# Compact values and 16-column products in a six-head attention

## The edit

The values are kept compactly as `v2`, 96 columns per tile of keys, with no zeros and no clearing. Each product streams the 16 columns of its head into that head's 16 output columns; a head's two tiles of keys add up there. The matmuls keep their number and their weights. The buffer `area_c` shrinks to what its later users need.

```diff
-        area_c = sb("area_c", [P, max(NT * H2 * (F2 + D2), 4 * H3 * P + B * C)])
+        area_c = sb("area_c", [P, 4 * H3 * P + B * C])
...
-        vexp = tiled(area_c[:, 0:NT * H2 * (F2 + D2)])
+        v2 = tiled(area_c[:, 0:NT * F2])
...
                 for k in range(4):
                     hd, nt = 2 * j + k // 2, k % 2
-                    m = mm(ps[:, 6 + u % 2, 0:F2], p2T[:, p % 3, tile(k)],
-                           vexp[:, u // TPB * TPB + nt, hd * F2:(hd + 1) * F2],
-                           start=(j == 0 and k == 0), stop=(j == 2 and k == 3))
+                    m = mm(ps[:, 6 + u % 2, hd * D2:(hd + 1) * D2], p2T[:, p % 3, tile(k)],
+                           v2[:, u // TPB * TPB + nt, hd * D2:(hd + 1) * D2],
+                           start=(j == 0 and k == 0), stop=(nt == 1), skip_group_check=True)
                 m.then_inc(s["av"], 1)
...
-            g.memset(vexp[:, :, :], 0.0)
             g.memset(ce_parts[:, :, :], 0.0).then_inc(s["zeros_ready"], 1)
...
-                v.tensor_copy(vexp[:, 4 * h:4 * h + 4, :].rearrange("p t (h c) -> p t h c", h=H2)[:, :, :, 0:D2],
-                              ps[:, bank, :].rearrange("p (t c) -> p t c", t=4)[:, :, 0:F2].rearrange(
-                                  "p t (h d) -> p t h d", h=H2)).then_inc(s["v_ready"], 1)
+                v.tensor_copy(v2[:, 4 * h:4 * h + 4, :], tiled(ps[:, bank, :], 4)[:, :, 0:F2]).then_inc(s["v_ready"], 1)
```

## What the kernel has to compute

```python
proj = jnp.einsum('bsd,pd->bsp', x, Wp) + bp
q, k, v = (proj[..., :H * DQK], proj[..., H * DQK:2 * H * DQK], proj[..., 2 * H * DQK:])
...
scores = jnp.einsum('bhqd,bhkd->bhqk', q, k) / jnp.sqrt(jnp.float32(DQK))
attn = jax.nn.softmax(scores, axis=-1)
out = jnp.einsum('bhqk,bhkd->bhqd', attn, v)
concat = out.transpose(0, 2, 1, 3).reshape(b, s, H * DV)
y = jnp.einsum('bsf,df->bsd', concat, Wo) + bo
```

## Where the time went without the edit

| what | before |
|---|---|
| time, median of 3 runs (lowest to highest) | 430.92 us (429.8 to 434.26) |
| span of the profiled execution, its time from first to last instruction | 430.1 us |
| mean granted TensorE clock in it | 0.975 |
| TensorE matmul, busy | 398.0 us (93%) |
| TensorE weight loads, busy | 288.9 us (67%) |
| VectorE, busy | 283.5 us (66%) |
| ScalarE, busy | 239.7 us (56%) |
| GpSimd, busy | 203.0 us (47%) |
| product matmuls, line 463: 192 records, busy | 26.3 us |
| their weight loads: 192 records, busy | 23.7 us |

### One profiled run, no edit

The page is one execution under the profiler, slowest core; times in us unless marked ns, Lnnn a source line. Parts: engine busy times, 40 slices in busy tenths (PEclk is TensorE's granted clock), DMA queues, the critical chain, the costliest instruction groups (busy, mean ns, idle before and its releaser), DMA issues.

```text
span 430.1 us, 6151 instructions
## 1 busy us (share of the span) xinstructions
PE 398.0 (93%) x1936; PEld 288.9 (67%) x1936; DVE 283.5 (66%) x608; ACT 239.7 (56%) x529; POOL 203.0 (47%) x180
## 2 busy tenths in 40 slices
PE   6999886899999598999999999999899998899995
PEld 2553343577778376777777777777677775687773
DVE  3466776447668998666666666656686779766662
ACT  1442442767768654565575566468766254556553
POOL 8500013000002754598599679645225125469764
PEclk9999996999999989999999999999899999999999
DMA  7200000000000310022013012100012000000000
GB/s 258 92 2 1 1 2 0 0 2 1 2 2 0 110 39 1 2 74 73 2 37 110 0 37 74 38 0 2 1 38 77 35 0 2 1 0 2 1 24 24
DMA packets 4860, 12.50 MB, mean 29 GB/s; under 512 B 480, under 2 KB 1504, under 8 KB 4704
## 3 DMA queue, kind: packets, MB, share of 16 engines
q1 hardware_dynamic: 4832, 12.15, 8.7%
HBM read 11.63 MB, written 0.52 MB: 28 GB/s over the span
## 4 chain that ended last, share of the span: by engine, by line
PE 74%; DVE 16%; ACT 5%; issue 3%; DMA 1%; POOL 1%; POOLq 0%; SPq 0%; DVEq 0%; ACTq 0%
PE ps L566 8%; PE ps L568 8%; PE ps L567 8%; PE ps L463 5%; PE ps L576 4%; PE ps L578 4%; PE ps L577 4%; PE ps L698 3%; PE ps L687 3%; PE ps L436 3%; PE ps L453 3%; DVE area_a L1665 2%; DVE area_a L1660 2%; PE ps L552 2%; PE ps L645 2%
## 5 line engine op out<-in xcount | busy, mean ns | idle before, releaser
L1205 POOL TENSOR_TENSOR hid_lo<-area_a,hid_hi 128x512 fp32r<-128x512 f32 x96 | 124.6, 1303 | 70.2 <-ACT hid_hi L1009 70.0
L1660 DVE TENSOR_TENSOR area_a<-ps,area_a 128x512 f32<-128x512 f32 x96 | 66.3, 690 | 64.3 <-ACT area_a L1002 59.6
L1002 ACT ACTIVATE area_a<-ps 128x512 f32<-128x512 f32 x96 | 57.0, 594 | 62.4 <-PE ps L568 62.2
L566 PE MATMUL ps<-x_hi,w_hi 128*128 128x512 f32 x192 | 85.9, 447 | 5.5 <-DVE area_a L1665 5.5
L568 PE MATMUL ps<-x_hi,w_lo 128*128 128x512 f32 x192 | 76.0, 396 | 0.0
L567 PE MATMUL ps<-x_lo,w_hi 128*128 128x512 f32 x192 | 75.6, 394 | 0.0
L1665 DVE TENSOR_TENSOR area_a<-ps,area_a 128x512 f32<-128x512 f32 x96 | 66.4, 692 | 3.8
L1009 ACT ACTIVATE hid_hi<-area_a 128x512 fp32r<-128x512 f32 x96 | 60.0, 626 | 14.9 <-DVE area_a L1665 14.8
L1191 POOL TENSOR_TENSOR w_lo<-w_in,w_hi 128x768 fp32r<-128x768 f32 x24 | 44.1, 1839 | 6.7 <-ACT w_hi L890 6.7
L566 PEld LDWEIGHTS ps<-x_hi,w_hi 128*128 128x128 f32 x192 | 36.9, 192 | 13.5 <-DVE area_a L1665 5.8
L568 PEld LDWEIGHTS ps<-x_hi,w_lo 128*128 128x128 f32 x192 | 36.5, 190 | 8.3
(11 more groups left out here) (265 smaller groups left out, 656.4 us busy)
## 6 DMA issues: line engine op xcount, KB each, us to landing
w_in<-experts_in SPq DMA_DIRECT2D x24, 384.0 KB, 3.0
pack<-pack_in SPq DMA_DIRECT2D x1, 1370.5 KB, 8.2
x<-x_in SPq DMA_DIRECT2D x2, 256.0 KB, 2.8
out<-x SPq DMA_DIRECT2D x2, 256.0 KB, 2.2
pack<-pack_in SPq DMA_DIRECT2D x1, 257.5 KB, 5.3
```

Source lines behind the costliest of these rows:

```text
L566: mm(bank, w_hi[:, k, cols], x_hi[:, half(half_)], start=True, stop=False)
L1002: a(sil[:, unit % 2, :], ps[:, 2 + 2 * (unit % 2), :], ACT.Silu).then_inc(s["silu"], 1)
L1205: g.tensor_tensor(hid_lo[:, u, :], hid[:, u, :], hid_hi[:, u, :].bitcast(F32), ALU.subtract).then_inc(s["hid_split"], 1)
L1660: v.tensor_tensor(sil[:, u, :], ps[:, 6 + k % 2, :], sil[:, u, :], ALU.mult).then_inc(s["scaled"], 1)
```

## Timing with the edit

The edit cost 10.6% of the run time.

| what | before | after |
|---|---|---|
| time, median of 4 runs (lowest to highest) | 431.81 us (429.8 to 434.26) | 477.62 us (476.11 to 478.59) |
| ratio, with its 95% interval | | 1.1058 (1.1008 to 1.1108): slower |
| span of the profiled execution | 430.1 us | 475.6 us |
| mean granted TensorE clock | 0.975 | 0.867 |
| product matmuls, 192 records, busy | 26.3 us | 42.9 us |

The account below looks back on a forecast made before the run. The prediction took TensorE's weight loads to pace the products where the change acts. From 430.9 us it took 0.7 for the matmul tails and 0.2 for the clearing, the copy counting 0: 430.0 us, range 427.8 to 432.2 us.

Parts of the forecast that it names:

- That weight loads and not columns pace the products: Attention products on TensorE: eight load weights for 0.97 us at either width, so narrowing saves only the tail, 0.7 us carried.
- 0.06 us a group: Last matmul's tail in each of 24 product groups: 1.13 less 1.07 us, 1.4 us at most in all.
- the halving of 1.4 us to 0.7: Tail saving of the product groups: ScalarE's work and the early next load eat part of 1.4 us, leaving 0.7 us.
- That clearing less and copying differently is worth next to nothing: GpSimd's start loses a 4.58 us memset, worth 0 to 0.3 us; the values' copy keeps 384 elements, worth 0.
- the strongest way to the other side: Attention: fewer streamed columns may lower TensorE's clock, one slice costing 5.4 us, 436 us; slower by over 1% had 0.08.
- engine time between the loads stays full: TensorE in the attention: it stays busy between weight loads, the argument against a lower clock and its 5.4 us.

## Looking back

### Why the prediction was wrong

The prediction was 430.0 us, no change beyond 1%, with a chance of 0.08 for slower; the kernel took 477.62 us. The main cause of the slowdown: with 16-column products TensorE's granted clock fell from 2.4 to 1.2 GHz at about 82.5 us and stayed there until 184 us, the rest of the attention, while TensorE was busy in every one of the last 100 us; the stage from the first product to the first matmul of the experts went from 61.6 to 103.9 us, 42.3 of the 45.5 us between the two profiled spans. Narrowing the products alone, with padding and clearing kept, gave 477.98 us; the compact values with 96 columns streamed gave 433.13 us, against 432.52 us for the kernel before in the same series; the narrow products with six added matmuls of 416 columns a step, which held the clock at 1.00, gave 452.72 us.

**That weight loads and not columns pace the products: right.** The prediction read it from a routing line of 16 columns that took as long as the products of 96, and allowed 0.06 us a group. In the one group after the change that ran at 2.4 GHz the next line started 1.00 us after the products, 1.06 us before it. At 1.2 GHz, three steps took 13.05 us with narrow and 13.22 us with wide products in one and the same run. The Trainium skill, TensorE: Matmul & The Clock Gate, section Back-to-back issue gap, says that the spacing of matmuls that each load weights is set by both operations. In this trace the loads have nearly all of it: eight take 0.97 us at 16 and at 96 columns alike in the kernel before. A side reading was off: ScalarE's 2.3 us of work in each round of 2.5 us counts records that overlap. From 104 to 134 us its records add up to 28.2 us and it is busy for 22.1, 1.8 us a round; in the sum only the halving of 1.4 us to 0.7 leaned on it.

**That clearing less and copying differently is worth next to nothing: right.** GpSimd now waits 5.82 us for the second package of weights instead of 1.31, and goes on at 10.53 us instead of 10.54. Keeping all of the compact layout under wide products left the time at 433.13 us beside 432.52.

**The step that failed.** The prediction named the lower clock as the strongest way to the other side, and set it aside with "engine time between the loads stays full". A TensorE that was full did not hold its clock here. Of the 96 columns, which streamed in the shadow of the next weight load, 80 multiplied zeros: they cost next to no time, but with them the clock stayed at 1.00 and without them it fell. Taking them away left TensorE as busy by the records (100.00 of 100 us), with fewer columns streamed, at 0.50. The evidence against the argument stood in its own premise: if the loads set the pace at both widths, busy time cannot tell the widths apart, and so it cannot vouch for the clock at either.

**And its price was too small.** The prediction sized the case by a pause, one slice of 10.75 us at 0.6 for 5.4 us, because the only low stretch it looked at came out of one. Here the cause lies in every step of the stage, and a clock once low stayed low almost to its end: with the first four of eight query tiles narrow and the rest wide it stayed at 0.50 through some 41 us of wide products, came back only after the last scores, with two groups of products left, and the kernel took 475.45 us. The right price was the whole stage at half the clock: loads of 192 ns became 333, three steps of 7.40 us became 13.05, and 24 steps at that rate come to 8 x 5.65 = 45 us more, an estimate; the stage measured 42.3 us more.

The Trainium skill, TensorE: Matmul & The Clock Gate, section HAM oscillation, describes a clock that falls while TensorE waits for a DMA between two bursts of matmuls. The dip ahead of the attention in the kernel before is like it in that TensorE waited, there for VectorE: it was busy for 0.54 and 0.51 us in two stretches of 2 us from 64 us on, and was then granted 0.50. The fall that costs the time is not: when wide products gave way to narrow ones at 116.1 us, TensorE was busy for 4.00 of 4 us and the clock fell all the same, so the measurement decides here.

What stays open is what in the matmuls counts for the clock. Four and ten added bf16 matmuls of 128 columns a step did not hold it (478.36 and 503.25 us), six and twelve of 416 columns did (452.72 and 480.38 us). The plain number of columns does not explain this: by the shapes of its records a step lost 8 x 80 = 640 columns by the change and got 10 x 128 = 1280 with ten added matmuls, which took 0.57 us (82.51 to 83.08), and the clock fell all the same. Whether the length of a matmul, its type or the columns in a given time decide, no run separates.

### What to carry to other kernels

Before columns are taken out of matmuls that are paced by their weight loads, ask what the TensorE clock stands on: the columns cost no time there, so taking them away saves almost nothing (0.06 us a group here), and they can be what keeps 2.4 GHz (45 us here). Read the granted clock and not the busy time, stage by stage, and price the risk as the whole stage at half the clock, since a clock once low may stay low almost to the end of the stage (here to beyond 176 us although the products were wide again from 137.7 us on). To try a narrower stream, narrow one half of the stage first: one run shows whether the clock holds.

### What the hardware showed that was not expected

- The clock in this stage has two standing states for the same instructions: wide products ran for 58 us at 1.00 when they found it high, and for some 41 us (137.7 to 178.5) at 0.50 when narrow ones had left it low. It came back behind the last score matmul, under wide products with no scores between them; narrow products in the same place did not bring it back.
- Columns of zeros hold it as columns of values do: 1.00 from 80 to 139 us with 80 of 96 columns zero, and 1.00 from 80 to 140 us with all 96 filled.
- More work can be faster: six matmuls of 416 columns added in each of 24 steps took the changed kernel from 477.62 to 452.72 us.
- Ten short added matmuls lost the clock sooner than four: it was 0.52 in the stretch of 84 to 88 us with ten and still 1.00 there with four. The two kernels entered the stage about 3 us apart, and this was not followed up.
